# Mamba front: both halves of the convolution on VectorE, and half of the angles' work in the first stage

## The chip, the cores and the metric

The kernel runs on all 8 cores of one Trainium2 chip. Time is device microseconds of the slowest core; the figure that counts is the median of several runs. The program is one launch: each core works on one of four batches, and two cores share a batch only in the last layer, where each does half of the tokens; nothing is exchanged between cores.

## The reference, cut to what matters

Four layers, each `x = x + attention(norm(x)) * silu(ffn(norm(x)))`, on 4 batches of 1024 tokens (L = 1024 per core) and 128 channels. The change lies in the first layer's Mamba block and its expert network, and in the angles that the second layer needs:

```python
# layer 0, attention (Mamba): E = 256 inner channels, 2 halves of 128; DCONV = 4
x = resid * rsqrt(mean(resid**2) + EPS) * norm_w
skip = x @ skip_w.T
x = x @ in_w.T
x = silu(conv1d_depthwise(x, conv_w, padding=[(3, 0)]) + conv_b)
delta = softplus(x @ Wd1.T @ Wd2_w.T + Wd2_b)
Bm, Cm = x @ WB.T, x @ WC.T
... # scan over the tokens with exp(delta * A)
# layer 0, experts: 16 in 4 groups
scores = sigmoid(xf @ router_w.T)
sb = scores + correction_bias
# 2 best groups by the sum of their 2 best, then 4 experts, weights = scores / sum
# layer 1, attention: positions 0..1023
ang = theta * idx
t -> concat([t * cos(ang), t * sin(ang)])
```

## The kernel before, in words

Five engines (TensorE, VectorE, ScalarE, GpSimd and SyncE, which issues the loads) each have a program of their own, written in order by hand and synchronised by semaphores; every engine executes in order. The program is a sequence of stages. Each ends with a barrier of all engines and gets its own buffers and semaphores (`stage`, L44). Channels lie on the 128 partitions and tokens along the free dimension; `CH` = 512 tokens are a chunk (NC = 2), which is one PSUM bank.

**First stage** (`first_norms`, L174). SyncE issues the loads one after another: the first half of x, the averaging matrix, the second half of x, then the other constants, the front's weights (`prefetch`) and, last, three loads for the angles (`Angles.sync_load`): the positions as 128x1024 numbers, theta, and `pick`. TensorE averages x over the channels (L211), VectorE subtracts the mean (L249), ScalarE squares (L229), TensorE averages again (L214), ScalarE takes logarithms and exponentials (L233 to L239), and VectorE multiplies (L254, L258).

**Mamba front** (`mamba_front`, L317). On TensorE: the router's logits (L1507), eight projections for the input and skip paths (L397), the first experts' gate and up products (L423) for k = 0 and 1, then the transposes of the router's weights (L1517), which need VectorE's choice. Then experts 2 to 4, the low product (L406), which needs `xs` of both halves, expert 5, the step products (L414), and experts 6 to 11 with their down products (L433). Steps k = 0 to 3 are the shared experts, 4 to 11 the routed ones. Two PSUM banks (`front`) and four (`ring`) go round.

On VectorE: first `angles.vector_turns` (L138, L140: position times theta, then the number of turns), then the router's choice (`vector_scores`, `vector_top`, L1564 to L1630: some forty small operations in a chain), then `product(k)` (L545: gate times up), the first half's convolution (L563 and three of L565), more products, the softplus' parts (L581, L592), `u` (L594), and, in between, the rest of the angles' reduction (`vector_rest`: L147, three of L150, and the clamp L153), a step after the products of k = 6 and 7. The stage ends with `vector_end` (L160, L161).

On GpSimd: the second half's convolution, four scalings (L375) and three additions (L381), then the routed experts' weighting (L389), which needs `wide`, the weights spread over the partitions by a store to memory and 16 loads back (SyncE, L1487, L1496).

On ScalarE: the evacuation of the projections, `silu(k)` (L466: `mf_sg`), `inputs(h)` (L470: `xs`, after the convolution of half h), the low product's evacuation (L499, L500), the softplus (L506 to L518), the angles' magnitude (L166).

## Time and profile before

| what | us |
|---|---|
| median of three runs | 1203.48 |
| lowest and highest of them | 1200.35, 1227.97 |
| profiled execution: span of the slowest core (core 4) | 1183.6 |
| spans of all eight cores in it | 1172.8 to 1183.6 |
| TensorE, VectorE, ScalarE, GpSimd busy on core 4 | 1030.1, 700.6, 520.9, 284.4 |
| mean granted TensorE clock of core 4 | 0.925 |

The span runs from a core's first to its last instruction; what lies around it (launch and end) is in the run's time and not in the span. The profile gives no total of its own for the execution, so the median stands beside the span. In a timeline row stand the start, the duration (of a whole group, where xN says that N instructions were merged), the engine, the line, the operation, what it writes and reads, and in brackets how long the engine had been idle and what ended that.

### The profile page before, as it was taken

Reading aid. Unit: us, or ns where it says so; the run is one execution under the profiler, and the core shown is the slowest. Engines: PE = TensorE matmul, PEld = TensorE weight load, DVE = VectorE, ACT = ScalarE, POOL = GpSimd, SP = SyncE. Lnnn points to the kernel's source line nnn. Section 1 sums busy time; section 2 is a strip of 40 time slices with the busy share of each in tenths; the row PEclk is TensorE's granted clock in tenths of the full one; section 3 lists DMA queues with packets and bytes.
Section 4 is the critical chain, followed back from the end, with each engine's and each line's share of the span. In section 5 each row is a group of like instructions: output and inputs, shape, how many; then the busy total and the mean of one; then the engine's idle time right before and its main releaser. Section 6 shows DMA issues by size and latency. Waiting matters only on the chain. (4 is left out here: it accounts for less than half of the span.)

```text
span 1183.6 us, 12642 instructions; the slowest of 8 cores (1172.8 to 1183.6 us)
## 1 busy us (share of the span) xinstructions
PE 1030.1 (87%) x4002; PEld 411.9 (35%) x4002; DVE 700.6 (59%) x1203; ACT 520.9 (44%) x895; POOL 284.4 (24%) x421
## 2 busy tenths in 40 slices
PE   7687888888999999999995797999999576899994
PEld 4232222454343444344453221222222142344431
DVE  3778999586343334333335774777785174777723
ACT  5365666513334333433334353566665541144551
POOL 1245676320000000000000622223232010544421
PEclk9887999998998999999997966999998886999997
DMA  5301000212500000000006273000000046700000
GB/s 124 74 0 29 0 1 0 68 59 72 181 1 0 1 1 0 1 1 0 1 1 144 49 147 81 6 5 4 8 5 8 8 143 164 226 1 6 6 6 16
DMA packets 21298, 48.65 MB, mean 41 GB/s; under 512 B 8521, under 2 KB 11402, under 8 KB 19074
## 3 DMA queue, kind: packets, MB, share of 16 engines
q1 hardware_dynamic: 19480, 47.02, 15.7%
q10 hardware_dynamic: 216, 0.66, 0.3%
q8 instruction: 32, 0.52, 0.2%
q0 software_dynamic: 1536, 0.16, 0.1%
q14 instruction: 34, 0.28, 0.1%
HBM read 42.93 MB, written 3.16 MB: 39 GB/s over the span
## 5 line engine op out<-in xcount | busy, mean ns | idle before, releaser
L2535 ACT ACTIVATE a_prob<-a_score 128x512 f32<-128x512 f32 (+3 forms) x384 | 184.7, 547 | 127.4 <-PE a_score L2490 88.5
L1376 DVE TENSOR_TENSOR f_hid<-f_pw,f_sg 128x512 f32<-128x512 f32 x160 | 107.1, 689 | 199.6 <-PE f_pw L1224 100.7
L2580 DVE TENSOR_REDUCE a_mx<-a_ring 128x1 f32<-128x512 f32 x288 | 187.2, 684 | 51.6 <-PE a_ring L2473 50.0
L1317 ACT ACTIVATE f_sg<-f_pg 128x512 f32<-128x512 f32 x162 | 96.2, 597 | 191.4 <-PE f_pg L1264 191.4
L2473 PE MATMUL a_ring<-e_kst,e_qst 72*128 72x512 bf16 x352 | 136.7, 402 | 17.5 <-DMA e_qst<-scratch3q 5.3
L2490 PE MATMUL a_score<-e_qst,e_kst 75*128 75x512 bf16 (+3 forms) x384 | 137.9, 375 | 12.2 <-DMA e_qst<-a_mrow 7.8
L1264 PE MATMUL f_pg<-xn,f_late 128*128 128x512 f32 x216 | 112.3, 602 | 2.9 <-ACT f_sg L1317 2.9
L1233 PE MATMUL f_acc<-f_hid,f_late 128*128 128x512 f32 x216 | 114.2, 612 | 0.0
L1951 POOL MEMSET vst<- 128x2048 f32 x2 | 3.6, 1804 | 417.8 <-POOLq L64 417.8
L2507 PE MATMUL a_acc<-a_prob,vst 128*32 128x512 f32 (+3 forms) x768 | 98.1, 585 | 0.1
L2473 PEld LDWEIGHTS a_ring<-e_kst,e_qst 72*128 72x128 bf16 x352 | 35.3, 101 | 130.7 <-DVE a_mx L2580 62.3
L743 POOL TENSOR_TENSOR ms_hc<-ms_hs,ms_c_sb 128x1024 f32<-128x1024 f32 x31 | 73.0, 2356 | 32.1 <-DVE ms_hs L766 32.1
L1763 PE MATMUL a_ring<-xn_own,e_w 128*128 128x512 f32 x136 | 69.1, 633 | 2.0 <-DVE a_mx L2575 1.3
L1803 DVE SCALAR_TENSOR_TENSOR e_sg<-e_th,a_ring 128x512 f32<-128x512 f32 x42 | 28.9, 688 | 70.3 <-ACT e_th L1789 70.3
L1789 ACT ACTIVATE e_th<-a_ring 128x512 f32<-128x512 f32 x42 | 25.1, 597 | 89.0 <-PE a_ring L1763 84.0
L659 PE MATMUL ms_p_y<-ms_hc,ident 128*128 128x512 f32 x124 | 59.7, 604 | 3.0 <-POOL ms_hc L743 2.2
L710 ACT ACTIVATE ms_decay<-delta,a_neg 128x512 f32<-128x512 f32 x64 | 43.9, 687 | 39.3 <-DVE ms_hs L766 39.2
L1264 PEld LDWEIGHTS f_pg<-xn,f_late 128*128 128x128 f32 x216 | 41.6, 193 | 55.7 <-issue 46.0
L1264 PE MATMUL f_pg<-xn,e_early 128*128 128x512 f32 x108 | 57.9, 620 | 2.3 <-ACT f_sg L1317 2.3
L2490 PEld LDWEIGHTS a_score<-e_qst,e_kst 75*128 75x128 bf16 x384 | 38.0, 101 | 62.4 <-ACT a_prob L2535 21.3
L1832 POOL TENSOR_TENSOR e_hid<-e_prod,wide 128x512 f32<-128x512 f32 x36 | 45.6, 1270 | 51.5 <-DVE e_prod L1813 51.5
L1233 PE MATMUL f_acc<-f_hid,e_early 128*128 128x512 f32 x108 | 57.4, 613 | 0.0
(371 smaller groups left out, 1455.7 us busy)
## 6 DMA issues: line engine op xcount, KB each, us to landing
e_w<-in_e_w SPq DMA_DIRECT2D x10, 768.0 KB, 18.8
f_late<-in_e_w SPq DMA_DIRECT2D x6, 1152.0 KB, 16.2
wide<-table SPq DMA_DIRECT2D x24, 256.0 KB, 11.3
e_early<-in_e_w SPq DMA_DIRECT2D x3, 1152.0 KB, 10.9
wide<-table SPq DMA_DIRECT2D x16, 128.0 KB
e_qst<-scratch2q SPq DMA_DIRECT2D x9, 192.0 KB
e_kst<-scratch2k SPq DMA_DIRECT2D x27, 64.0 KB
e_kst<-scratch3k SPq DMA_DIRECT2D x27, 64.0 KB
```

Source lines behind the costliest of these rows:

```text
L659: mm = pe.matmul(cut(p_y, c), ident[:, :], cut(hc[:, m % BUF, :], c), start=(m % NS == 0), stop=False, skip_group_check=True)
L743: pool.tensor_tensor(hc[:, m % BUF, :], hs[:, m % BUF, :], c_sb[:, m % 2, :], ALU.mult).then_inc(hc_ready, 1)
L1233: pe.matmul(acc[:, :], weight(r, 1), hid[:, k % BUF, :], start=(r == 0), stop=(r == NB - 1)).then_inc(down_mm, 1)
L1264: pe.matmul(pg[:, k % 2, :], weight(r, 0), cut(xn, c), start=True, stop=True).then_inc(gate_mm, 1)
L1317: act.activation(sg[:, k % BUF, :], pg[:, k % 2, :], ACT.Silu).then_inc(sg_ready, 1)
L1376: dve.tensor_tensor(hid[:, k % BUF, :], pw[:, r % QUAD, :], sg[:, k % BUF, :], ALU.mult).then_inc(hid_ready, 1)
L1763: pe.matmul(ring.bank(entry), self.w[:, r, i, :], self.xn[:, c * CH:(c + 1) * CH], start=True, stop=True).then_inc(ring.filled, 1)
L2473: mm = pe.matmul(slot[:, 0:k1 - k0], qst[0:ROWS, h, q0:q0 + P], kst[0:ROWS, h, k0:k1], start=True, stop=True)
L2490: mm = pe.matmul(slot[:, 0:CH - lo], kst[:, h, g * P:(g + 1) * P], qst[:, h, qc * CH + lo:(qc + 1) * CH], start=True, stop=True)
L2507: mm = pe.matmul(acc[32 * hh:32 * hh + 32, lo:CH], vst[:, g, h0 + hh, :], prob[:, g % 2, hh, lo:CH], start=(g == 0), stop=(g == KT - 1), s ...
L2535: act.activation(prob[:, g % 2, hh, lows[g]:CH], score[:, n % NSC, 0:CH - lows[g]], ACT.Exp, scale=scale).then_inc(prob_ready, 1)
L2580: dve.tensor_reduce(mx[:, hh, qt, half:half + 1], slot[:, 0:k1 - k0], AX.X, ALU.max).then_inc(ring.emptied, 1)
```

## The change

It does three things.

- **Convolution:** GpSimd no longer computes the second half. VectorE does both, each as one `tensor_scalar` and three `scalar_tensor_tensor`, the first behind products 0 and 1, the second behind product 2. ScalarE's `inputs(h)` waits for four steps of either half.
- **Angles' data:** the 128x1024 positions are no longer loaded. One load of 128x141 numbers brings 0 to 127, the eight block starts 0, 128, ..., 896, theta and `pick`; it is issued second, behind the first half of x. VectorE adds the two with broadcasts to get the positions.
- **Angles' work:** the positions and the two products with theta stand ahead of the subtractions in the first stage; the turns (now with the subtraction of the rounding constant) and the first part of the reduction behind them. The Mamba front begins with the second part, ahead of the choice; the third part and the clamp follow the products of k = 6 and 7.

```diff
+    def vector_angles(self, dve):
+        step = self.first = Steps(dve, self.steps)
+        dve.wait_ge(self.loaded, 16)
+        shape = [P, self.BLOCK, P]
+        step(dve.tensor_tensor(self.pos[:, :, :], self.small[:, 0:P].unsqueeze(1).to_broadcast(shape),
+                               self.small[:, P:P + self.BLOCK].unsqueeze(2).to_broadcast(shape), ALU.add))
+        for g in range(2):
+            step(dve.tensor_scalar(self.ang[:, g, :], self.pos[:, :, :].rearrange("p a t -> p (a t)"),
+                                   self.theta[:, g:g + 1], None, ALU.mult))
     def vector_turns(self, dve):
+        ang, turns, step = self.ang, self.turns, self.first
+        step(dve.tensor_scalar(turns[:, :, :], ang[:, :, :], 1 / self.TWO_PI, self.MAGIC, ALU.mult, ALU.add))
+        step(dve.tensor_scalar(turns[:, :, :], turns[:, :, :], -self.MAGIC, None, ALU.add))
+        self.take_part(dve, step, self.PART1)
+    def vector_rest(self, dve):
+        step = Steps(dve, self.steps, self.FIRST)
+        self.take_part(dve, step, self.PART2)
+        yield
+        self.take_part(dve, step, self.PART3)
+        yield
+        step(dve.tensor_scalar(self.ang[:, :, :], self.ang[:, :, :], 3.1415925, -3.1415925, ALU.min, ALU.max))
...
                 load(sp, x_in[0], [(cut(x, 0), cut(io["x"], 0))])
+                angles.sync_load(sp)
                 load(sp, average_in, consts[0:1])
...
                 prefetch(sp)
-                angles.sync_load(sp)
...
+                angles.vector_angles(dve)
                 for c in range(NC):
                     dve.wait_ge(x_in[c], 16)
                     dve.wait_ge(mean_mm, c + 1)
                     dve.tensor_tensor(cut(dev, c), cut(x, c), cut(mean, c), ALU.subtract).then_inc(dev_ready, 1)
+                angles.vector_turns(dve)
...
             def _(pool):
-                pool.wait_ge(pad_set, 1)
-                weights.wait_small(pool)
-                wait_inputs(pool, 1)
-                for k in range(NT):
-
-                    out = conv[:, 1, :] if k == 0 else z[:, k % 2, :]
-                    pool.tensor_scalar(out, padded[:, 1, k:k + L], cw[:, 1, k:k + 1], 1.0, ALU.mult, ALU.mult
-                                       ).then_inc(tap_ready, 1)
-                    if k > 0:
-                        pool.wait_ge(tap_ready, k + 1)
-                        if k > 1:
-                            pool.wait_ge(conv_steps[1], k - 1)
-                        pool.tensor_tensor(conv[:, 1, :], conv[:, 1, :], out, ALU.add).then_inc(conv_steps[1], 1)
...
-                    act.wait_ge(conv_steps[h], NT - h)
+                    act.wait_ge(conv_steps[h], NT)
...
                 dve.wait_ge(pad_set, 1)
-                for _ in angles.vector_turns(dve):
-                    pass
+                turns = angles.vector_rest(dve)
+                next(turns)
                 router.vector_scores(dve)
                 router.vector_top(dve)
-                turns = angles.vector_rest(dve)
                 product(0)
                 product(1)
...
+                for h in range(2):
+                    wait_inputs(dve, h)
+                    for k in range(NT):
+                        tap = padded[:, h, k:k + L]
...
+                    product(2 + h)
+                for k in range(4, BEFORE):
                     product(k)
-                next(turns)
```

On VectorE, the end of the first stage and the start of the front (n_: first stage, an_ and trig: angles, mf_: front, e_: router) stood so before:

```order
L249 TENSOR_TENSOR n_dev<-x,n_mean 128x512 x2
L254 SCALAR_TENSOR_TENSOR s<-n_dev,n_weight,n_root 128x512 x2
L258 TENSOR_TENSOR xn<-n_dev,n_root 128x512 x2
...
L548 MEMSET mf_padded 128x2x3
L549 MEMSET mf_one 128x1
L138 TENSOR_SCALAR an_ang<-an_pos,an_theta 128x1024 x2
L140 TENSOR_SCALAR trig<-an_ang 128x2048
L1564 MEMSET e_ones 128x16
L1576 TENSOR_TENSOR e_lin<-e_sc,e_r_bias 128x128
```

and stand so now:

```order
L139 TENSOR_TENSOR an_pos<-an_small 128x1024
L142 TENSOR_SCALAR an_ang<-an_pos,an_small 128x1024 x2
L260 TENSOR_TENSOR n_dev<-x,n_mean 128x512 x2
L148 TENSOR_SCALAR trig<-an_ang 128x2048
L149 TENSOR_SCALAR trig<-trig 128x2048
L153 SCALAR_TENSOR_TENSOR an_ang<-trig,an_ang 128x2048
L266 SCALAR_TENSOR_TENSOR s<-n_dev,n_weight,n_root 128x512 x2
...
L153 SCALAR_TENSOR_TENSOR an_ang<-trig,an_ang 128x2048
L1562 MEMSET e_ones 128x16
L1574 TENSOR_TENSOR e_lin<-e_sc,e_r_bias 128x128
```

Six angle operations moved into the first stage, around the subtractions, and one is left ahead of the choice. On VectorE, from the products behind the choice to the end of the low product's evacuation, before:

```order
L545 TENSOR_TENSOR mf_prod<-mf_ring,mf_sg 128x512 x2
L563 TENSOR_SCALAR mf_conv<-mf_padded,e_cw 128x1024
L565 SCALAR_TENSOR_TENSOR mf_conv<-mf_padded,e_cw,mf_conv 128x1024 x3
L545 TENSOR_TENSOR mf_prod<-mf_ring,mf_sg 128x512 x3
L147 TENSOR_SCALAR trig<-trig 128x2048
```

and now:

```order
L543 TENSOR_TENSOR mf_prod<-mf_ring,mf_sg 128x512 x2
L561 TENSOR_SCALAR mf_conv<-mf_padded,e_cw 128x1024
L563 SCALAR_TENSOR_TENSOR mf_conv<-mf_padded,e_cw,mf_conv 128x1024 x3
L543 TENSOR_TENSOR mf_prod<-mf_ring,mf_sg 128x512
L561 TENSOR_SCALAR mf_conv<-mf_padded,e_cw 128x1024
L563 SCALAR_TENSOR_TENSOR mf_conv<-mf_padded,e_cw,mf_conv 128x1024 x3
L543 TENSOR_TENSOR mf_prod<-mf_ring,mf_sg 128x512 x2
L573 TENSOR_TENSOR mf_rest<-mf_front,parts 32x512 x2
```

Four operations for the second half have come between products 2 and 3, and the angle step behind product 4 is gone. TensorE's and ScalarE's instructions keep their order.

## Rows read from the trace of the kernel before

**Rows 1.** Cores, the longest one: span and mean granted TensorE clock.

```profile
core 4: 1183.6 us, clock 0.925
```

**Rows 2.** Windows, core 4: PE, PEld, DVE, ACT, POOL busy (count), clock, DMA.

```profile
25.70:38.00 12.30, 6.46 (x15) 2.42 (x14) 11.88 (x13) 4.64 (x7) 11.94 (x7) 0.97 0.01 1
...
43.40:48.00 4.60, 4.58 (x13) 2.37 (x14) 4.51 (x5) 1.77 (x3) 0.00 (x0) 0.56 0.09 14
```

**Rows 3.** Timeline of core 4, first stage and the start of the front.

```profile
1.19 0.42 SPq L101 DMA_DIRECT2D average<-in_average  x1
...
3.73 4.00 PE L211 MATMUL n_mean<-x,average 128*128 128x512 f32 x4 [3.73 <-DMA average<-in_average]
...
5.92 0.69 DVE L249 TENSOR_TENSOR n_dev<-x,n_mean 128x512 f32<-128x512 f32 x1 [5.02 <-PE n_mean L211]
...
7.84 0.69 DVE L249 TENSOR_TENSOR n_dev<-x,n_mean 128x512 f32<-128x512 f32 x1 [1.23 <-PE n_mean L211]
...
14.06 1.41 DVE L254 SCALAR_TENSOR_TENSOR s<-n_dev,n_weight,n_root 128x512 f32<-128x512 f32 x2 [5.54 <-ACT n_root L239]
...
17.77 1.93 PE L1507 MATMUL mf_acc<-e_r_w,xn 128*128 128x16 f32 x16 [1.75 <-PEq L64]
```

**Rows 4.** Timeline of core 4, VectorE in the front: angles and choice.

```profile
22.75 1.54 DVE L138 TENSOR_SCALAR an_ang<-an_pos,an_theta 128x1024 f32<-128x1024 f32 x2 [4.86 <-DMA an_pick<-in_a_pick]
...
25.73 0.29 DVE L1576 TENSOR_TENSOR e_lin<-e_sc,e_r_bias 128x128 f32<-128x128 f32 x1
...
28.65 2.09 DVE L1585 TENSOR_TENSOR e_beats<-e_gsum 128x128 f32<-128x128 f32 x1
...
32.03 2.40 DVE L1589 TENSOR_TENSOR e_beats<-e_beats,e_ties 128x128 f32<-128x128 f32 x1
...
35.88 2.13 DVE L1599 TENSOR_SCALAR e_rank<-e_gmask 128x32 f32<-128x32 f32 x1
```

**Rows 5.** Timeline of core 7, VectorE: the first of these operations there.

```profile
26.01 0.29 DVE L1585 TENSOR_TENSOR e_beats<-e_gsum 128x128 f32<-128x128 f32 x1
```

**Rows 6.** Timeline of core 4, GpSimd: the first addition of its convolution.

```profile
28.25 2.35 POOL L381 TENSOR_TENSOR mf_conv<-mf_conv,mf_z 128x1024 f32<-128x1024 f32 x1
```

**Rows 7.** Timeline of core 4, ScalarE and TensorE around the wait.

```profile
32.12 0.60 ACT L466 ACTIVATE mf_sg<-mf_ring 128x512 f32<-128x512 f32 x1 [1.12 <-PE mf_ring L423]
...
43.41 1.88 PE L1517 MATMUL mf_front<-ident,e_weight 128*16 128x128 f32 x8 [10.47 <-DVE e_weight L1630]
...
53.98 3.60 PE L406 MATMUL mf_front<-xs,e_w_low 128*96 128x512 f32 x8
```

**Rows 8.** Timeline of core 4, a convolution half and the second half's `xs`.

```profile
44.60 0.74 DVE L563 TENSOR_SCALAR mf_conv<-mf_padded,e_cw 128x1024 f32<-128x1024 f32 x1
...
45.38 3.93 DVE L565 SCALAR_TENSOR_TENSOR mf_conv<-mf_padded,e_cw,mf_conv 128x1024 f32<-128x1024 f32 x3
...
50.94 1.14 ACT L470 ACTIVATE xs<-mf_conv,e_cb 128x1024 f32<-128x1024 f32 x1
```

**Rows 9.** Timeline of core 4, the end of the front and the scan's start.

```profile
60.36 2.48 POOL L389 TENSOR_TENSOR mf_hid<-mf_prod,wide 128x512 f32<-128x512 f32 x2 [22.39 <-DMA wide<-table]
...
75.41 2.19 ACT L518 ACTIVATE mf_za<-mf_za,mf_one 128x1024 f32<-128x1024 f32 x2
...
75.59 2.28 DVE L150 SCALAR_TENSOR_TENSOR an_ang<-trig,an_ang 128x2048 f32<-128x2048 f32 x1
...
78.91 1.09 ACT L466 ACTIVATE mf_sg<-mf_ring 128x512 f32<-128x512 f32 x2
...
79.17 1.23 DVE L592 TENSOR_TENSOR delta<-mf_z,mf_za 128x1024 f32<-128x1024 f32 x1
...
81.57 0.68 DVE L545 TENSOR_TENSOR mf_prod<-mf_ring,mf_sg 128x512 f32<-128x512 f32 x1
...
93.50 2.35 DVE L161 SCALAR_TENSOR_TENSOR trig<-an_ang,an_pick,trig 128x2048 f32<-128x2048 f32 x1
...
97.47 1.01 PE L644 MATMUL ms_p_b<-parts,sel 96*128 96x512 bf16 x2 [3.91 <-PEq L64]
```

More of the change, by code:

```diff
@@ L118 @@
     MAGIC = 1.5 * 2**23
-    FIRST = 3
+    FIRST, REST = 6, 3
+    BLOCK = L // P
     def __init__(self, io, sb, sem, trig):
         self.io, self.trig = io, trig
-        self.pos, self.theta, self.pick = sb("pos", [P, L]), sb("theta", [P, 2]), sb("pick", [P, 3])
+        self.small = sb("small", [P, P + self.BLOCK + 5])
+        self.theta, self.pick = self.small[:, P + self.BLOCK:P + self.BLOCK + 2], self.small[:, P + self.BLOCK + 2:]
+        self.pos = sb("pos", [P, self.BLOCK, P])
         self.ang, self.turns = sb("ang", [P, 2, L]), trig
@@ L128, in sync_load @@
     def sync_load(self, sp):
-        load(sp, self.loaded, [(self.pos[:, :], self.io["pos"]), (self.theta[:, :], self.io["a1_theta"]),
-                               (self.pick[:, :], self.io["a1_pick"])])
-    def vector_turns(self, dve):
-        ang, turns = self.ang, self.turns
-        step = Steps(dve, self.steps)
-        dve.wait_ge(self.loaded, 48)
-        for g in range(2):
-            step(dve.tensor_scalar(ang[:, g, :], self.pos[:, :], self.theta[:, g:g + 1], None, ALU.mult))
+        load(sp, self.loaded, [(self.small[:, :], self.io["a1_angle"])])
@@ new lines, in vector_turns, with take_part @@
+    def vector_turns(self, dve):
+        ang, turns, step = self.ang, self.turns, self.first
+        step(dve.tensor_scalar(turns[:, :, :], ang[:, :, :], 1 / self.TWO_PI, self.MAGIC, ALU.mult, ALU.add))
+        step(dve.tensor_scalar(turns[:, :, :], turns[:, :, :], -self.MAGIC, None, ALU.add))
+        self.take_part(dve, step, self.PART1)
+    def take_part(self, dve, step, part):
+        step(dve.scalar_tensor_tensor(out=self.ang[:, :, :], in0=self.turns[:, :, :], scalar=-part,
+                                      in1=self.ang[:, :, :], op0=ALU.mult, op1=ALU.add))
@@ L139, in vector_turns @@
+    def vector_rest(self, dve):
+        step = Steps(dve, self.steps, self.FIRST)
+        self.take_part(dve, step, self.PART2)
         yield
-        step(dve.tensor_scalar(turns[:, :, :], ang[:, :, :], 1 / self.TWO_PI, self.MAGIC, ALU.mult, ALU.add))
+        self.take_part(dve, step, self.PART3)
         yield
-    def vector_rest(self, dve):
-        ang, turns = self.ang, self.turns
-        step = Steps(dve, self.steps, self.FIRST)
-        step(dve.tensor_scalar(turns[:, :, :], turns[:, :, :], -self.MAGIC, None, ALU.add))
-        yield
-        for part in (self.PART1, self.PART2, self.PART3):
-            step(dve.scalar_tensor_tensor(out=ang[:, :, :], in0=turns[:, :, :], scalar=-part, in1=ang[:, :, :],
-                                          op0=ALU.mult, op1=ALU.add))
-            yield
-        step(dve.tensor_scalar(ang[:, :, :], ang[:, :, :], 3.1415925, -3.1415925, ALU.min, ALU.max))
+        step(dve.tensor_scalar(self.ang[:, :, :], self.ang[:, :, :], 3.1415925, -3.1415925, ALU.min, ALU.max))
@@ L155, in vector_end @@
     def vector_end(self, dve):
         ang, turns = self.ang, self.turns
-        step = Steps(dve, self.steps, self.FIRST + 5)
+        step = Steps(dve, self.steps, self.FIRST + self.REST)
         dve.wait_ge(self.mag_ready, 1)
@@ L584, in _ @@
                     product(k)
-                    next(turns)
+                    next(turns, None)
                 dve.wait_ge(a_ready, 1)
@@ L2856, in layouts @@
     sine = row // HD % 2
-    o["a1_theta"] = c(rows1(f["L1_attn_theta"].reshape(P)).T)
-    o["a1_pick"] = np.stack([sine - 1, sine, (1 - sine) * (np.pi / 2)], axis=1).astype(np.float32)
+    place = np.concatenate([np.arange(P), np.arange(0, L, P)])
+    o["a1_angle"] = c(np.concatenate([np.broadcast_to(place, (P, place.size)), rows1(f["L1_attn_theta"].reshape(P)).T,
+                                      np.stack([sine - 1, sine, (1 - sine) * (np.pi / 2)], axis=1)],
+                                     axis=1).astype(np.float32))
     o["a1_four"] = (row[:, None] // 16 % 4 == np.arange(4)[None, :]).astype(np.float32)
```

24 lines of the change are left out of this document (9 added, 15 removed).

## The prediction

> **What bounds the kernel now.** I read the cores first. Core 4 has the longest span, 1183.6 us [rows 1]. The median of the three runs, 1203.48 us, lies 19.9 us above it; I keep these 19.9 us as what lies around the span, so that what is taken from core 4's span is taken from the time. Over the whole program TensorE is busy 87% of the span, but the change touches only the first two stages; the next one, the scan, begins at 97.47 us [rows 9]. So only the waits there count.
>
> Next comes TensorE's own timeline in the Mamba front. Its transposes of the router weights start at 43.41 us, after an idle of 10.47 us that ends with VectorE's `e_weight` [rows 7]. TensorE was therefore free at 43.41 - 10.47 = 32.94 us. This is the wait to attack. VectorE's timeline shows two causes. It starts the angles only at 22.75 us, after 4.86 us of idling for the last of three angle loads, then does its angle work, and starts on the scores at 25.73 us [rows 4], though TensorE's logits were done at 17.77 + 1.93 = 19.7 us [rows 3] and ScalarE's sigmoid of them some 0.3 us later. And inside the choice three small operations take 2.09, 2.40 and 2.13 us [rows 4]. On core 7 the first of them, with the same shape, takes 0.29 us [rows 5]: there it ran before GpSimd's convolution had begun. On core 4 GpSimd's add runs from 28.25 to 30.60 us [rows 6], and `e_beats` ends at 28.65 + 2.09 = 30.74 us [rows 4], as if it had been let go by that add's end. The choice takes from 25.73 to about 43.4 us, 17.6 us, mostly for this reason.
>
> **Part 1: the first stage.** SyncE's second load is now the 128x141 angle table, so the averaging matrix and the second half of x are issued one slot later. A slot is some 0.46 us, of which the issue itself is 0.42 us [rows 3]. TensorE began on that matrix at 3.73 us, 2.5 us after its issue [rows 3]. The table takes the same slot and is about as large (72 KB for 64 KB), so I put its landing at 3.9 us. VectorE, which waits for it ahead of its first subtraction, then adds the positions (not in the trace; a one-input operation of 128x1024 takes 0.77 us [rows 4], a two-input one 1.23 us [rows 9]; this one has two inputs, so I take 1.23) and does the two products (1.54): it is free at 6.8 us. The subtraction began at 5.92 us [rows 3] and would now be ready at 6.4, so it goes at 6.8: the stage shifts by 0.5 us (matrix alone) to 1.5 us (table 0.6 late). I take 0.9 us. Behind the second subtraction, which ended at 7.84 + 0.69 = 8.5 us [rows 3] and now ends at 9.0 to 9.4, come three operations on 128x2048: two with one input, at most 1.54 us each by the 1.54 for two of 128x1024 [rows 4], and one of 2.28 us [rows 9], 5.4 in all. They end by 14.8 us at the latest. VectorE idled 5.54 us there, up to 14.06 us, now about 15.0 [rows 3]. They cost nothing; should the table land 1 us later still, some tenths of this cover would be used up.
>
> **Part 2: the choice starts earlier and runs undisturbed.** The front began at 17.77 us [rows 3], now 18.7. One 2.28 us angle step comes first, ending at 21.0; the scores are ready at 20.0 + 0.9, so the choice starts at 21.2 where it started at 25.73. Of its 17.6 us the three blocked rows lose at least 1.80, 2.11 and 1.84 us (0.29 us taken for the clean length of each), 5.75 together; three more blocked ones (the pairs, the ties' product, the mask) bring it to about 8.7 us by the same count. So the weights are there between 21.2 + 17.6 - 5.8 = 33.0 and 30.0 us. TensorE comes free at 32.94 + 0.9 = 33.8 us: either way it no longer waits, and the transposes start at 33.8, 9.6 us earlier. Now the end of TensorE's own first experts is late next.
>
> The row shows an operation held until GpSimd's add ends [rows 4, 6]. The Trainium skill, page "SBUF — State Buffer", section "SBUF: two separate sides", says that VectorE operations with two SBUF inputs or in a two-port mode and GpSimd exclude each other for a whole instruction. By that rule all the 11.9 us that GpSimd is busy with its seven operations [rows 2] could be added to the choice, against the 8.7 us I count from rows; the sum would be the same by both, since either leaves TensorE as the last one.
>
> **Part 3: the second convolution half on VectorE.** The seven GpSimd operations go (off the path except for the blocking), and four VectorE ones come: 0.74 and 3.93 us in three, 4.7 us with their gaps [rows 8]. Queued behind them on VectorE are the experts' products and then ScalarE's `xs` for the second half, which TensorE's low product needs. This chain now decides. ScalarE's second `mf_sg` ends at 32.72 us [rows 7], now 33.6; product 0.7, to 34.3; first half 4.7, to 39.0; product 0.7, to 39.7; second half 4.7, to 44.4; `xs` 0.1 + 1.14 [rows 8], to 45.7. TensorE, given its old 10.6 us from the transposes to the low product [rows 7], is there at 44.4 us, so it waits 1.3 us or, at the full clock, up to 2.5. The row of 43.40 to 48.00 us, behind the 10 us idle, has a granted clock of 0.56, near the lower of the two levels, 1.2 and 2.4 GHz [rows 2], where the whole span has 0.925 [rows 1]; without that idle the matmuls there should run at the upper level, but VectorE's chain hides this gain. The low product took 3.60 us, to 57.58 us [rows 7]. Its first quarter needs only the first half of `xs` and goes ahead; the other 2.7 us end at 48.4. **Gain up to here: 57.6 - 48.4 = 9.2, rounded down to 9.1 us.**
>
> The weights' way through memory moves too: GpSimd's first routed product began 16.95 us after the transposes [rows 7, 9], now 50.7 us. That is 2.3 us after the low product, where it was 2.8: not later, in relation.
>
> **Part 4: the end of the front.** VectorE loses two of the three 2.28 us angle steps there [rows 9], and a 1.2 us one in a gap, which was free. Seen in old times: the logarithms start at 75.41 us, the first half ends at 76.5; `delta` and `u`, 1.23 us each, end at 79.0, the clamp done before; the `mf_sg` for the next product ends at 79.5 [rows 9]. The product on VectorE began at 81.57 us [rows 9], held by the angle steps; it can now begin at 79.5. TensorE's next expert, GpSimd's product and the last two angle operations (to 93.50 + 2.35 = 95.85 us, which end the stage; the scan's first matmul follows at 97.47 [rows 9]) all hang behind it. **Gain 2.0 us;** late next is ScalarE's own chain.
>
> **Sum.** 9.1 + 2.0 = 11.1 us, with the 0.9 us shift already in. 1183.6 - 11.1 + 19.9 = 1192.4 us, 0.9% less. GpSimd also gets one setup instruction ahead of its first scalar product in the next layer; of the one that it had in the front, nothing shows on any wait, so I count it as zero.
>
> **The rivals.** (a) *The choice isn't freed* (chance 0.05). Were something else than GpSimd blocking it, the weights would come at 21.2 + 17.6 = 38.8, and the chain of part 3 would start behind two products at 40.1: `xs` at 51.4, low product at 54.1, a gain of 3.5 + 2.0 = 5.5: 1198.0 us. Against it is core 7's row [rows 5].
> (b) *The clock falls in the new wait* (0.15). TensorE idles 1.3 to 2.5 us before the low product. Should the clock go as at 43.40 us, the 2.7 us there become up to 5.4: gain 11.1 - 2.7 = 8.4: 1195.1 us. For it is the row at 0.56; against, that the idle there was four times as long [rows 2].
> (c) *More comes* (0.15): the shift is 0.5 instead of 0.9, and one later stretch of low clock in the front goes as well. What one is worth, the row at 0.56 shows: 4.58 us of TensorE there would be 2.6 at the upper level, 2.0 less [rows 2]. Gain 11.1 + 0.4 + 2.0 = 13.5: 1190.0 us. Against it, nothing in the change keeps TensorE busier there.
> (d) *Slower* (0.03): the table is late. VectorE executes in order and holds both subtractions for it. The loads of the angles released VectorE at 22.75 us before [rows 4]; if the table with its short rows shared that fate, VectorE would be free at 25.5 us, the second subtraction would end at 26.9 where it ended at 8.5 [rows 3], and the stage would be 18.4 us late in place of 0.9: 1192.4 + 17.5 = 1209.9 us. It decides from a landing at 16.3 us on, where the shift eats the 12.0 us of the rest. Against it, the averaging load in that slot took 2.5 us [rows 3].
>
> **How the numbers follow.** The forecast of 1192.4 us, with its neighbourhood of 10 to 12.5 us gain, has 0.6; (a) to (d) have 0.38; 0.02 is for later stages that fall otherwise. The three runs before differ by 3 us and more, so I widen by that: 1187 to 1199 us takes in (a), (b) and (c). About 2% either way (1179.4 and 1227.6 us) can be told from no change; no case but unforeseen ones reaches it: faster 0.02, same 0.96, slower 0.02.
>
> **What would show it.** Right: the transposes start at 33 to 35 us with little idle before them; `e_beats` takes 0.3 us; the low product waits for `xs` near 45 to 46 us; the scan begins near 86 us instead of 97.5. Wrong: `e_beats` still at 2 us (part 2), the first subtraction later than 7.5 us (part 1), the transposes still waiting for `e_weight`, or a scan that starts after 90 us.

## The result and the profile after

| | median us (runs) | against before |
|---|---|---|
| before | 1205.4 (8) | |
| after | 1193.8 (8) | 0.9887 [0.9864, 0.9910] |
| after, another chip | 1199.7 (9), before 1208.5 (20) | 0.9904 [0.9870, 0.9939] |

By these ratios the change is worth 1.0 to 1.1%, 11.6 to 13.6 us; the forecast was 0.9908 of the median shown, 11.1 us. Both intervals lie below 1, and the gain is well under the 2% that the forecast named for a change that can be told. The ratios leave out the executions in which one die ran over 1% longer than the other at a lower clock (in one of 1288.8 us after, cores 4 to 7 have 0.79 to 0.80) and those over 1.5% above the fastest, so they aren't the quotients of the medians, 0.9903 and 0.9927.

The profiled spans don't show the gain: core 4 has 1190.8 us after for 1183.6 before, the mean of the eight cores is 1187.6 for 1178.7. Only the front is shorter; why the rest is longer comes below, under "Why the times fell more than the front". The profile shows which parts of the sum came true. In the profiled execution of the kernel after, core 0 is the slowest; I read core 4, as in the prediction. First its span, then its first stage on SyncE, VectorE and TensorE, and its choice on VectorE:

```profile
core 0: 1195.4 us, clock 0.909
...
core 4: 1190.8 us, clock 0.913
```

```profile
1.19 0.42 SPq L101 DMA_DIRECT2D an_small<-in_a_angle  x1
...
4.30 1.23 DVE L139 TENSOR_TENSOR an_pos<-an_small 128x1024 f32<-128x1024 f32 x1 [3.40 <-DMA an_small<-in_a_angle]
...
7.14 0.69 DVE L260 TENSOR_TENSOR n_dev<-x,n_mean 128x512 f32<-128x512 f32 x1
...
12.36 2.29 DVE L153 SCALAR_TENSOR_TENSOR an_ang<-trig,an_ang 128x2048 f32<-128x2048 f32 x1
15.17 1.41 DVE L266 SCALAR_TENSOR_TENSOR s<-n_dev,n_weight,n_root 128x512 f32<-128x512 f32 x2 [0.51 <-ACT n_root L249]
...
18.89 2.30 PE L1505 MATMUL mf_acc<-e_r_w,xn 128*128 128x16 f32 x16 [1.77 <-PEq L64]
```

```profile
21.64 0.29 DVE L1574 TENSOR_TENSOR e_lin<-e_sc,e_r_bias 128x128 f32<-128x128 f32 x1 [0.18 <-ACT e_sc L1540]
...
22.91 0.29 DVE L1583 TENSOR_TENSOR e_beats<-e_gsum 128x128 f32<-128x128 f32 x1
...
25.02 0.18 DVE L1597 TENSOR_SCALAR e_rank<-e_gmask 128x32 f32<-128x32 f32 x1
...
30.26 0.29 DVE L1628 TENSOR_TENSOR e_weight<-e_weight,e_recip 128x128 f32<-128x128 f32 x1
```

The table lands at 4.3 us, the first subtraction starts at 7.14, and the router's product 18.89 - 17.77 = 1.1 us later than before [rows 3]. The angle operations behind the subtractions end at 14.65 us, 0.51 before they would be in the way. The choice takes 8.9 us where it took 17.6, and `e_beats` 0.29 us instead of 2.09 [rows 4].

Ahead of the transposes the twelve projections took, before:

```profile
19.55 7.19 PE L397 MATMUL mf_front<-s,e_w 128*128 128x512 f32 x12
```

Now they take 8.51. From there to the low product, on TensorE, ScalarE and VectorE:

```profile
21.03 8.51 PE L395 MATMUL mf_front<-s,e_w 128*128 128x512 f32 x12
...
35.58 1.04 PE L1515 MATMUL mf_front<-ident,e_weight 128*16 128x128 f32 x8
...
44.18 1.02 PE L404 MATMUL mf_front<-xs,e_w_low 128*96 128x512 f32 x2
47.68 4.46 PE L404 MATMUL mf_front<-xs,e_w_low 128*96 128x512 f32 x6 [2.47 <-ACT xs L468]
...
34.92 0.60 ACT L464 ACTIVATE mf_sg<-mf_ring 128x512 f32<-128x512 f32 x1 [1.12 <-PE mf_ring L421]
...
42.52 3.92 DVE L563 SCALAR_TENSOR_TENSOR mf_conv<-mf_padded,e_cw,mf_conv 128x1024 f32<-128x1024 f32 x3
```

The transposes no longer wait, and start 7.8 us earlier than before [rows 7]. Their neighbour in the forecast, the wait for the second half's `xs`, is there with 2.47 us. Behind it six products take 4.46 us. The clock of the windows tells why, before (first fence, the two stretches ahead of the transposes) and after:

```profile
17.00:22.00 5.00, 4.23 (x20) 2.95 (x21) 0.09 (x2) 2.16 (x3) 0.00 (x0) 0.81 0.64 152
22.00:27.00 5.00, 4.74 (x9) 1.39 (x8) 4.04 (x6) 3.20 (x5) 1.22 (x1) 0.85 0.00 0
```

```profile
17.00:22.00 5.00, 3.23 (x19) 2.64 (x18) 3.56 (x8) 1.56 (x2) 0.00 (x0) 0.83 0.15 41
22.00:27.00 5.00, 5.00 (x7) 1.95 (x6) 4.37 (x24) 1.66 (x3) 0.00 (x0) 0.50 0.00 0
...
47.00:53.00 6.00, 5.32 (x9) 2.15 (x10) 1.54 (x3) 3.09 (x6) 1.27 (x1) 0.72 0.50 116
...
56.00:60.00 4.00, 3.29 (x6) 0.91 (x4) 1.82 (x3) 1.86 (x3) 0.16 (x1) 0.73 0.00 0
60.00:64.00 4.00, 4.00 (x5) 1.51 (x5) 1.18 (x2) 1.28 (x2) 0.00 (x0) 0.50 0.00 0
```

The column behind the busy times is the granted clock: 1.00 is 2.4 GHz, 0.50 the lower level, 1.2 GHz; the values between them in these rows are means over a stretch with a fall in it. Up to 64 us it falls three times: ahead of the transposes, at the low product, and at 57 to 64 us behind the step products. The end of the front:

```profile
57.32 3.30 PE L412 MATMUL mf_front<-mf_low,e_w 64*128 64x512 f32 x4 [0.70 <-DVE mf_z L579]
...
71.67 2.19 ACT L516 ACTIVATE mf_za<-mf_za,mf_one 128x1024 f32<-128x1024 f32 x2
...
75.85 0.69 DVE L543 TENSOR_TENSOR mf_prod<-mf_ring,mf_sg 128x512 f32<-128x512 f32 x1 [0.52 <-ACT mf_sg L464]
...
90.35 1.01 PE L642 MATMUL ms_p_b<-parts,sel 96*128 96x512 bf16 x2 [3.91 <-PEq L64]
```

From the logarithms to the next product on VectorE it is 75.85 - 71.67 = 4.18 us (6.16 before, rows 9), from there to the scan 14.50 (15.90). The scan begins 7.1 us earlier than before on this core, 7.7 in the mean of the eight (95.4 to 87.7).

### The profile page after: what moved, and what is told of

Same layout as the page of the kernel before. It is cut to its first block and busy times, and to the rows that moved or that the text cites. A ratio compares the mean times of both kernels' runs of the same rounds, so it can differ in the third digit from the quotient of the medians.

```text
span 1195.4 us, 12636 instructions; the slowest of 8 cores (1183.4 to 1195.4 us)
## 1 busy us (share of the span) xinstructions
PE 1050.6 (88%) x4002; PEld 420.6 (35%) x4002; DVE 697.2 (58%) x1208; ACT 520.4 (44%) x895; POOL 271.3 (23%) x414
## 3 DMA queue, kind: packets, MB, share of 16 engines
q1 hardware_dynamic: 19192, 46.56, 14.9%
## 5 line engine op out<-in xcount | busy, mean ns | idle before, releaser
L2488 PE MATMUL a_score<-e_qst,e_kst 75*128 75x512 bf16 (+3 forms) x384 | 136.4, 371 | 11.9 <-DMA e_qst<-a_mrow 7.5
L1262 PE MATMUL f_pg<-xn,e_early 128*128 128x512 f32 x108 | 61.2, 652 | 3.1 <-ACT f_sg L1315 3.1
L1231 PE MATMUL f_acc<-f_hid,e_early 128*128 128x512 f32 x108 | 62.9, 667 | 0.8 <-DVE f_hid L1374 0.8
L1830 POOL TENSOR_TENSOR e_hid<-e_prod,wide 128x512 f32<-128x512 f32 x36 | 45.7, 1272 | 51.4 <-DVE e_prod L1811 51.3
## 6 DMA issues: line engine op xcount, KB each, us to landing
f_late<-in_e_w SPq DMA_DIRECT2D x6, 1152.0 KB, 15.2
e_early<-in_e_w SPq DMA_DIRECT2D x3, 1152.0 KB, 10.5
```

The costliest lines, as they stand in the source:

```text
L1231: pe.matmul(acc[:, :], weight(r, 1), hid[:, k % BUF, :], start=(r == 0), stop=(r == NB - 1)).then_inc(down_mm, 1)
L1262: pe.matmul(pg[:, k % 2, :], weight(r, 0), cut(xn, c), start=True, stop=True).then_inc(gate_mm, 1)
L2488: mm = pe.matmul(slot[:, 0:CH - lo], kst[:, h, g * P:(g + 1) * P], qst[:, h, qc * CH + lo:(qc + 1) * CH], start=True, stop=True)
```

## The experiments

All times are medians of 6 to 12 runs, all ratios against runs of the kernel before on the same chip: 1208.8 us for `conv_only` to `conv_first`, 1208.5 for `before_again`, `after_again`, `fill10` and `cf28`, 1210.2 for `cf_again`, `cf_step` and `cf28_step`. The columns to the right are read from the profile as means of the eight cores, in us: start of the transposes, of the (last part of the) low product, length from the first step product to the logarithms, start of the scan.

| kernel | us | ratio | transposes | low | to logs | scan |
|---|---|---|---|---|---|---|
| before (first profile) | 1205.4 | | 42.2 | 53.2 | 14.3 | 95.4 |
| after (first profile) | 1193.8 | 0.9887 | 34.7 | 46.8 | 16.4 | 87.7 |
| conv_only | 1200.1 | 0.9927 [0.9899, 0.9955] | 34.1 | 46.4 | 16.2 | 90.0 |
| angles_only | 1204.2 | 0.9957 [0.9931, 0.9984] | 39.4 | 51.0 | 16.1 | 92.6 |
| fill_wait | 1201.5 | 0.9916 [0.9886, 0.9945] | 34.6 | 49.3 | 14.9 | 88.7 |
| conv_first | 1197.4 | 0.9904 [0.9867, 0.9940] | 34.6 | 43.8 | 15.2 | 83.8 |
| before_again | 1208.9 | 0.9996 [0.9963, 1.0028] | 42.2 | 53.5 | 16.7 | 99.2 |
| after_again | 1199.7 | 0.9904 [0.9870, 0.9939] | 34.6 | 46.7 | 15.2 | 86.6 |
| fill10 | 1196.2 | 0.9901 [0.9869, 0.9933] | 34.3 | 46.4 | 16.6 | 87.1 |
| cf28 | 1194.7 | 0.9893 [0.9843, 0.9943] | 33.1 | 43.7 | 15.4 | 84.0 |
| cf_again | 1196.1 | 0.9891 [0.9864, 0.9918] | 34.0 | 43.8 | 16.0 | 84.6 |
| cf_step | 1191.8 | 0.9847 [0.9813, 0.9881] | 34.3 | 44.0 | 13.8 | 82.9 |
| cf28_step | 1192.7 | 0.9865 [0.9837, 0.9893] | 33.3 | 43.7 | 13.8 | 82.5 |
| fill10_step | 1192.5 | 1.0057 [1.0006, 1.0108], see below | 34.5 | 46.6 | 13.8 | 84.4 |

**The two halves of the change apart.** `conv_only` is the kernel before with both convolution halves on VectorE and the angles as they were; `angles_only` is the kernel after with the second half back on GpSimd.

```diff
# conv_only, against before
             def _(pool):
-                pool.wait_ge(pad_set, 1)
...
-                        pool.tensor_tensor(conv[:, 1, :], conv[:, 1, :], out, ALU.add).then_inc(conv_steps[1], 1)
...
+                for h in range(2):
+                    wait_inputs(dve, h)
+                    for k in range(NT):
# angles_only, against after
             def _(pool):
+                pool.wait_ge(pad_set, 1)
...
+                        pool.tensor_tensor(conv[:, 1, :], conv[:, 1, :], out, ALU.add).then_inc(conv_steps[1], 1)
```

> The kernel before with the convolution change alone: both halves on VectorE, GpSimd idle there, the angles as they were. Theory A (GpSimd's operations held up the choice, and TensorE waited for it): e_beats takes 0.3 us, the choice 8.9 us instead of 16.9, the transposes start near 34.5 us (mean over the cores; 42.2 before), the low product waits for xs of the second half until about 46.5, the scan starts near 89 us (95.4 before), and the time falls by about 6 us. Rival B (the choice is long for its own sake, and the gain of the change comes from the angles): the transposes stay at 41 to 42 us, the second half's convolution comes on top, the scan starts at 96 us or later and the time doesn't fall.

> The kernel before with the angles' change alone: the table loaded second, the angles' work in the first stage, GpSimd keeps the second half of the convolution. Theory A: the first stage is 1.0 us longer, the choice starts near 21.9 us instead of 24.9 but is still held up by GpSimd, so that the transposes start near 39 us instead of 42.2; two angle steps less at the end give 1 to 2 us more; the scan starts near 90.5 us and the time falls by 4 to 5 us. Rival B (the angles carry the whole gain): the transposes start at 34 to 35 us and the scan at 88 us. Rival C (GpSimd now begins its convolution at the same moment as the choice and blocks more of it): nothing is gained before the transposes, the scan starts at 93 us or later.

Of `conv_only` the choice on VectorE (core 4), then of `angles_only` (core 4):

```profile
24.90 0.29 DVE L1564 TENSOR_TENSOR e_lin<-e_sc,e_r_bias 128x128 f32<-128x128 f32 x1
...
33.52 0.29 DVE L1618 TENSOR_TENSOR e_weight<-e_weight,e_recip 128x128 f32<-128x128 f32 x1
```

```profile
21.58 0.29 DVE L1586 TENSOR_TENSOR e_lin<-e_sc,e_r_bias 128x128 f32<-128x128 f32 x1
...
22.85 0.29 DVE L1595 TENSOR_TENSOR e_beats<-e_gsum 128x128 f32<-128x128 f32 x1
...
32.93 2.40 DVE L1632 TENSOR_TENSOR e_equal<-e_equal,e_lin 128x128 f32<-128x128 f32 x1
...
36.48 2.40 DVE L1634 TENSOR_TENSOR e_weight<-e_sc,e_above 128x128 f32<-128x128 f32 x1
...
39.68 0.29 DVE L1640 TENSOR_TENSOR e_weight<-e_weight,e_recip 128x128 f32<-128x128 f32 x1
```

Without GpSimd's convolution the choice takes 8.9 us wherever it starts. With it the choice starts 3.3 us earlier than in `conv_only` and ends 6.2 later: GpSimd's work has only moved on to later operations of the choice. That the blocking comes from GpSimd is shown; rival (a) of the prediction is out. The first stage of `conv_only` isn't shifted (first subtraction at 6.28 us in the mean of the cores, before 6.33, after 7.54), so the shift of 1.0 us at the router's product belongs to the angles alone. The two halves' gains at the scan are 5.4 and 2.8 us, where 7.7 came together. `angles_only` was expected near 90.5 us and has 92.6: four of its cores (2, 3, 6, 7) run at a granted clock of 0.81 in the front and start the scan at 95.1 us in the mean, the other four at 90.2. By those four the angles alone gain 5.2 us, so the halves overlap, and that 5.4 and 2.8 nearly add up says nothing.

**Filling TensorE's wait.** `fill_wait` puts twenty 128x128 products between the two parts of the low product, `fill10` ten. Their results are overwritten.

```diff
                     for h in range(2):
+                        if c == 0 and h == 1:
+                            front.wait_free(pe, ("low", 1))
+                            keep_clock(pe, front.bank(("low", 1)), weights.experts[:, 0, 0, :], 10)
                         pe.wait_ge(xs_ready, h + 1)
```

> The changed kernel with 20 more 128x128 matmuls of TensorE into a free bank in its wait for xs of the second half. On three of eight cores of the changed kernel's profile the rest of the low product took 4.3 us instead of 2.8 behind that 2.5 us wait. Theory A (the granted clock falls in that wait): with the filling every core has 2.8 us there and the scan starts 0.5 to 1 us earlier in the mean over the cores; the time is 0 to 1 us less. Rival B (the fall comes from elsewhere, for instance from the load of the other cores): as many cores as before have 4.3 us and nothing changes, or the scan starts later because the filling ends behind xs.

> Ten products on a free bank in TensorE's wait for the second half's inputs (2.3 us by the 0.23 us of one in the run with twenty), so that the engine has no idle time of over 1 us there and isn't kept longer than before. Theory 1 (the clock falls for the wait): the granted clock stays 1.00 from 44 to 56 us on all cores, the second part of the low product starts at the same 46.8 us in the mean and takes 2.8 us on every core where three of eight had 4.3; the scan starts 0.5 to 0.8 us earlier than in the kernel after. Theory 2 (what delays it isn't the clock): the second part takes as long as before on those cores and the scan starts where it did, near 87.7.

Twenty were too many: they outlast the wait. On the six cores that aren't at 0.81 the last part of the low product starts 5.3 us behind the first one, for 3.5 in the kernel after, so it is 1.8 us late; with cores 4 and 5, at 0.81, the mean in the table is 2.5 late. The six products take 2.74 us on the six cores, and these start the scan at 86.7 us in spite of the delay, as five of them have the short 13.7 us to the logarithms. With ten, on TensorE (core 4):

```profile
45.09 2.39 PE L107 MATMUL mf_front<-e_ew 128*128 128x128 f32 x20
47.73 2.81 PE L407 MATMUL mf_front<-xs,e_w_low 128*96 128x512 f32 x6 [0.25 <-ACT xs L471]
```

The six products take 2.81 us at the same place where they took 4.46, and 2.81 or 2.82 on all eight cores. So the clock is what made them long, and the fill cures it. Yet the scan starts at 87.1, no earlier than after by more than executions differ: the length to the logarithms went to 16.6 us, since the fall behind the step products stayed. Theory 1 held for the low product and not for the scan; the 0.5 to 0.8 us aren't seen, and the 1.00 that it expected up to 56 us ends earlier on five cores (0.84 to 0.97 over 44 to 56 us).

**Removing the wait instead.** `conv_first` puts each half's convolution ahead of its half's products.

```diff
-                product(0)
-                product(1)
                 weights.wait_small(dve)
                 for h in range(2):
                     wait_inputs(dve, h)
...
-                    product(2 + h)
+                    product(2 * h)
+                    product(2 * h + 1)
```

> The changed kernel with the first half's convolution ahead of products 0 and 1 (VectorE idles 3.3 us there for TensorE), and the second ahead of products 2 and 3. Theory A (from the choice to the low product VectorE's chain decides): the first convolution begins at 30.5 us instead of 36, xs of the second half is there near 42.5 instead of 47, the low product is then set by TensorE (third expert behind product 2), ends near 47 instead of 50, and the scan starts 2.5 to 3 us earlier than the changed kernel's 87.7. Rival B (TensorE's own queue decides, VectorE's chain is cover): the low product moves by less than 1 us or comes later, since experts 2 to 4 wait for products 0 to 2, and the scan starts at 87 to 89 us.

The low product is one piece of eight matmuls, 2.9 us earlier than its last part was, and the scan starts 4.0 us earlier than in the first profile of after, somewhat more than expected. The times don't show it: 0.9904 and, as `cf_again`, 0.9891, with after at 0.9887 and 0.9904. Of the versions with both halves of the change none so far is told apart from after by its time. Two executions of one changed kernel differ by about 1 us at the scan too: 87.7 and 86.6 for after, 83.8 and 84.6 here.

**The clock ahead of the transposes.** `cf28` is `conv_first` with four more filler products at the end of the first stage.

```diff
-CLOCK_STEPS, CLOCK_TAIL, CLOCK_SCAN, CLOCK_FIRST = 8, 16, 16, 24
+CLOCK_STEPS, CLOCK_TAIL, CLOCK_SCAN, CLOCK_FIRST = 8, 16, 16, 28
```

> As conv_first (each half's convolution ahead of its half's products), with 28 filler products at the end of the first stage for 24, which take 0.9 us more in a wait of 2.0 us ahead of the router's product. Theory 1 (that wait makes the clock fall at 18 to 27 us on some cores, and so TensorE comes free late): the granted clock is 1.00 there, TensorE starts its first ring product near 30.2 instead of 31.1 us in the mean, and the scan starts near 83.0 instead of 83.8, the time near 0.990 of before. Theory 2 (the clock falls for another reason, or the fall is not what makes it late): the fall is there as before, and the ring product starts at 31.1; the scan at 83.8.

Its core 0, on TensorE, has no fall there:

```profile
11.62 6.42 PE L107 MATMUL n_mean<-average 128*128 128x128 f32 x56
18.89 1.93 PE L1504 MATMUL mf_acc<-e_r_w,xn 128*128 128x16 f32 x16 [0.85 <-PEq L64]
20.67 5.59 PE L395 MATMUL mf_front<-s,e_w 128*128 128x512 f32 x12
```

The twelve projections take 5.59 us, where they took 8.51 on the fully slowed core above. Four cores of eight keep 1.00 at 17 to 27 us, where none did in `conv_first` and two did in `cf_again`; the first ring product starts at 29.7 us in the mean, for 31.1 and 30.6. The low product doesn't move (43.7 for 43.8): `conv_first` is bound by VectorE's chain, and not by TensorE, as its expectation had it for the low product. So Theory 1 is right on the clock, on four cores, and wrong on the scan, which stayed at 84.0.

**Why the times fell more than the front.** In the first pair of profiles the front gained 7.7 us, the times 13.6. I took both kernels again on one chip.

> The kernel before, taken once more with the kernel after on one chip, to see whether the times fell by more than the front did because later stages gained too. Theory A (only the front gained): the profiled front is as in the first profile, scan start near 95.4 us in the mean of the cores, and what lies behind it (span less scan start) is the same as in the kernel after to 3 us. Theory B (the earlier front also changes later stages): what lies behind the scan start is some 5 us longer here than in the kernel after. Theory C (the front itself varies): the scan start is 98 us or more here. Ratio against itself 1.000 within 0.003.

> The kernel after, beside the run before_again. Theory A: scan start near 87.7 us in the mean, 7.7 us earlier than before_again, and a time some 8 us below it. Theory B: the time some 12 us below it, the rest behind the scan start shorter by some 4. Either way ratio 0.987 to 0.993.

The kernel before now starts its scan at 99.2 us, 3.8 later than in its first profile, and the pair differs by 12.6: Theory C. Rows of one core in each (`before_again` core 1, then `after_again` core 1):

```profile
50.00:97.00 47.00, 44.15 (x74) 16.56 (x72) 27.74 (x28) 24.87 (x31) 14.40 (x8) 0.73 0.18 44
140.00:190.00 50.00, 47.33 (x115) 16.62 (x114) 50.00 (x45) 31.33 (x43) 35.58 (x16) 0.81 0.00 0
290.00:340.00 50.00, 48.99 (x147) 20.89 (x148) 15.56 (x25) 19.86 (x30) 0.00 (x0) 0.94 0.45 150
```

```profile
50.00:97.00 47.00, 33.67 (x72) 11.22 (x71) 33.77 (x31) 28.47 (x36) 21.91 (x11) 0.86 0.10 19
140.00:190.00 50.00, 40.19 (x114) 13.82 (x114) 50.00 (x45) 31.93 (x44) 36.13 (x16) 1.00 0.00 1
290.00:340.00 50.00, 50.00 (x105) 18.20 (x104) 13.86 (x22) 13.12 (x22) 0.00 (x0) 0.81 0.38 127
```

There is a steady granted clock of 0.81, between the two levels, in stretches of tens of us; the same work keeps TensorE busy 47.3 us of 50 at 0.81 and 40.2 at 1.00. In `before_again` all eight cores have it at 140 to 190 us, and already from 53 us in the front; in `after_again` none has it so early, but six of eight at 290 to 340. The Trainium skill, page "TensorE: Matmul & The Clock Gate", section "Part 1: The HAM clock gate", tells of a limiter of the peak current that takes a whole die to 13/16 of the clock, which is 0.8125. The level agrees; the reach doesn't, in these profiles: in `angles_only` cores 2, 3, 6 and 7 stand at 0.81 at 140 to 190 us and the other four at 1.00, in `fill_wait` cores 4 and 5 alone. Over whole executions the slowest core's mean clock is 0.884 in `before_again` (median of nine runs) and 0.910 in `after_again` (five).

What lies behind the scan's start is in the profile some 10 us longer after (1096.7 for 1086.2 us in the mean), though the slowest core's span is 1193.0 for 1202.0. The clock at 290 to 340 us sorts this. In the fourteen profiles 20 cores have 0.94 or more there, and the rest behind the scan's start takes them 1075.8 to 1088.0 us; the other 92 have 0.79 to 0.81 and take 1095.7 to 1111.0. On either side the two kernels agree: 1083.2 us in the first profile of before and 1083.0 on the two such cores of `after_again` without the stretch, 1100.6 on two cores of `before_again` and 1101.3 on six of `after_again` with it. TensorE is busy for nearly all of the 50 us there, so its clock counts; at 140 to 190 us it is VectorE that is busy 50.00 us of 50, and the six cores of `before_again` that have 0.81 only there and in the front take 1081.4. Both cases stand side by side in one profile, that of `fill10_step` (the kernel after with fillers, below), cores 1 and 4:

```profile
core 1: 1160.3 us, clock 0.948
...
core 4: 1190.8 us, clock 0.915
```

```profile
290.00:340.00 50.00, 50.00 (x133) 19.84 (x132) 19.72 (x30) 15.54 (x28) 0.00 (x0) 1.00 0.12 37
```

```profile
290.00:340.00 50.00, 50.00 (x109) 18.54 (x108) 14.81 (x23) 13.05 (x23) 0.00 (x0) 0.81 0.30 99
```

So at a like clock what the change gains in the profiles is the front's gain and nothing more, and a stretch at 0.81 behind it goes with about 20 us more (1101.8 for 1082.2 in the mean), which is more than the whole change brings. What the times show beyond the front comes from where these stretches fall. Whether the change causes that stays open: at 290 to 340 us two of the 16 cores in the two profiles of before have 0.79 to 0.81, but 90 of the 96 in the twelve others, `angles_only` among them. At 140 to 190 us ten of the eleven profiles without GpSimd's convolution have no core at 0.81 and `fill_wait` has two; of the three with it `before_again` has eight, `angles_only` four, and the first profile of before none.

**The fall behind the step products.** `cf_step` is `conv_first`, again run as `cf_again`, with three fillers (0.7 us) where TensorE waits 0.7 us for a bank; `cf28_step` has them on `cf28`.

```diff
                 for h, c in halves:
+                    if (h, c) == (1, 0):
+                        ring.wait_free(pe, ("gate", BEFORE + 1))
+                        keep_clock(pe, ring.bank(("gate", BEFORE + 1)), weights.experts[:, 0, 0, :], 3)
                     step_product(h, c)
```

> conv_first once more (each half's convolution ahead of its half's products), as the base of the next two. The scan starts near 83.8 us in the mean of the cores; from the first step product to the logarithms 15.2 us, which is made up of cores near 14.3 (granted clock 1.00 from 50 to 64 us) and cores near 16 (a fall to 0.50 at 53 to 60). Ratio 0.987 to 0.993 of before.

> conv_first with three filler products (0.7 us) between the step products of the first and the second half, where TensorE waits 0.7 us for a bank. Theory 1 (the two short waits at the step products let the clock fall): the granted clock stays 1.00 from 50 to 64 us on all cores, the step products to the logarithms take 14.3 to 14.5 us on every core, and the scan starts near 83.0. Theory 2 (one wait so short isn't what decides, the clock falls for the whole of the work there): falls to 0.50 at 53 to 60 us as before on about half of the cores, 15.2 us in the mean, the scan near 83.8.

> cf_step with 28 for 24 filler products at the end of the first stage. Theory 1: TensorE is free near 29.7 us, which VectorE's chain hides (low product at 43.7 as in cf28), and the scan starts as in cf_step. Theory 2 (an execution's early falls and later falls go together): fewer falls at 53 to 60 us than in cf_step, and a scan some 0.5 us earlier.

TensorE on core 1, `cf_again` and then `cf_step`:

```profile
49.16 1.98 PE L412 MATMUL mf_front<-mf_low,e_w 64*128 64x512 f32 x4
51.85 3.35 PE L412 MATMUL mf_front<-mf_low,e_w 64*128 64x512 f32 x4 [0.70 <-DVE mf_z L578]
55.13 3.78 PE L421 MATMUL mf_ring<-xn,e_ew 128*128 128x512 f32 x4
```

```profile
49.66 1.98 PE L412 MATMUL mf_front<-mf_low,e_w 64*128 64x512 f32 x4
51.57 0.94 PE L107 MATMUL mf_ring<-e_ew 128*128 128x128 f32 x6
52.44 1.98 PE L412 MATMUL mf_front<-mf_low,e_w 64*128 64x512 f32 x4
54.35 1.98 PE L421 MATMUL mf_ring<-xn,e_ew 128*128 128x512 f32 x4
```

With the fill all sixteen cores of the two runs take 13.77 or 13.78 us to the logarithms, where `cf_again` has 13.69 to 17.03; the clock is 1.00 from 50 to 64 us on each. The scan starts at 82.9, and the time is the best measured: 1191.8 us, 0.9847 [0.9813, 0.9881], `cf_again` beside it 0.9891 [0.9864, 0.9918]. The two intervals overlap, so it is the timeline that shows the gain. The four further fillers add nothing that can be told, and whether early and late falls go together isn't decided by them.

**The kernel after with both fills**, its order of work unchanged:

> The kernel after, with the ten fillers in the wait for the second half's inputs and the three between the step products, its order of work unchanged. If the two falls of the clock are all that the front lost behind the low product, every core takes 5.3 us from the second part of the low product to the step products and 13.8 us from there to the logarithms (the kernel after: 5.9 and 16.4 in the mean), and the scan starts near 84.3 us in the mean of the cores, where the kernel after has 87.7 and the forecast was 86; ratio 0.985 to 0.989 of before. If something else takes them, one of the two lengths stays where it was and the scan starts after 86.

It does what the expectation's first case says, on every core: 5.3 us, 13.77 or 13.78 us, the scan at 84.4 in the mean. Its ratio did not: 1.0057 [1.0006, 1.0108] where 0.985 to 0.989 was expected. It rests on three executions here and two of eleven of before, at 1183.1 and 1187.7 us, whose slowest cores have mean clocks of 0.928 and 0.926; the slowest cores of the three here have 0.912 to 0.917. The medians of all are 1192.5 and 1209.2 us. So the kernel before at the higher clock is faster than the changed kernel at the lower: the time alone doesn't show this change, and this group speaks neither for nor against it.

## Where the prediction was right and where it wasn't

The predicted time, 1192.4 us, lies 1.4 us from the median of the first runs (1193.8), inside the range; but the agreement is better than the steps, and in part luck. Rival (b)'s 1195.1 us is as near, so the time doesn't decide between them. By the prediction's own signs the scan on core 4, at 90.35 us, is past the 90 that would show it wrong, the mean of the cores, 87.7, isn't; the first subtraction, with its sign at 7.5 us, comes at 7.14 on core 4 and 7.54 in the mean. On core 4 the front's sum came out at 7.1 us instead of 11.1:

| term | forecast | core 4 |
|---|---|---|
| shift of the first stage | 0.9 | 1.1 |
| end of the choice | 30.0 to 33.0 | 30.6 |
| transposes start | 33.8 | 35.6 |
| wait for `xs` | 1.3 to 2.5 | 2.5 |
| last part of the low product takes | 2.7 | 4.5 |
| gain to the low product's end | 9.1 | 5.4 |
| from there to the logarithms | 0 | -1.7 |
| logarithms to the next product | 2.0 | 2.0 |
| from there to the scan | 0 | 1.4 |

- **Part 1 held.** The table took 3.1 us from its issue and VectorE was free 0.3 us later than said. Rival (d) was far off. The three operations behind the subtractions, costed at nothing, cost nothing, with 0.5 us of cover left.
- **Part 2 held** in its first half, and the experiments show its reason. Of the choice's 17.2 us in the mean of the cores 8.9 are left, so GpSimd took 8.3, near the 8.7 counted from rows and not the 11.9 that the whole of GpSimd's busy time would be (by the rule quoted there from the Trainium skill, "SBUF — State Buffer", section "SBUF: two separate sides", the rows agree in kind: an operation is held, 2.40 us in `angles_only` for one that takes 0.29). The mis-sized term was "TensorE comes free at 32.94 + 0.9 = 33.8": I shifted its old time, and the clock in the projections ahead of it was another, 0.50 for 0.85 at 22 to 27 us. They took 8.51 us for 7.19, and with the router's product 1.7 us more.
- **Part 3:** chain and wait were right, 2.0 us late with TensorE (47.7 us for 45.7). Rival (b) came true here, on this core and two others of eight: 4.46 us for 2.7. I gave it 0.15, and named only the low product, as if a fall could sit only there.
- **Part 4:** the 2.0 us are exact, 6.16 to 4.18 us. 1.4 more came behind them. Before, TensorE waited for that product and its matmuls ran slowed:

```profile
82.31 2.08 PE L423 MATMUL mf_ring<-xn,e_ew 128*128 128x512 f32 x2 [1.62 <-DVE mf_prod L545]
```

  Now the four matmuls of this kind start together and take 1.98 us. `conv_only`, with the old angles, has 5.9 and 11.6 us for the two lengths (logarithms to product, product to the last angle operations), `angles_only` 4.2 and 10.6 (before has 6.2 and 11.6 in the mean of the cores, after 4.2 and 10.5), so both gains belong to the angles. The 1.7 us lost ahead of them are the fall behind the step products: fills at the two places bring the scan to 84.4 us, 11.0 earlier than in the first profile of before. That is the size of the forecast's 11.1, but not its sum: 7.4 us come up to the low product's end instead of 9.1, 0.5 from there to the logarithms, 2.0 to the product and 1.1 behind it. As changed, the kernel gives 3.3 us of it back to the clock.
- **What lies around the span** was wrong: not 19.9 us. In every run that lists both, the time is 1.7 to 1.9 us more than the longest span. The profiled execution of before was then one of about 1185 us, 18 below the median, with no core at 0.81 at 140 to 190 or 290 to 340 us, and I transferred its spans to a median of other executions. What clock those had isn't known; on another chip the slowest core of before had 0.884 in the mean, for 0.925 in that profile. The end figure came out near all the same, by luck: the 0.81 in the front of before, with which on one chip the two scans' starts lie 12.6 us apart, and the 20 us that go with a stretch behind the front are in no term of the sum.

## What to carry to other kernels

Small VectorE operations in a chain paid here for a large GpSimd operation beside them: 0.29 us became 2.4, so compare the same shape on a core or a moment without it. A start that is taken over from an old trace has its clock in it; when a change shifts waits about, price the matmuls behind each wait at both levels of the clock, and look at short waits too. A filler product into a free bank is worth trying at each TensorE wait ahead of a bound chain, no longer than the wait: twenty made the low product 1.8 us late where ten cost nothing. And before two profiles' spans are compared, compare their clocks stretch by stretch.

## What the runs showed of the hardware

- A wait of 0.70 us between two groups of step products, filled, kept the clock at 1.00 over 50 to 64 us on all 24 cores of three profiles. Unfilled, in `cf_again`, seven of eight cores have 0.76 to 0.88 there, which at 0.50 makes 3.4 to 6.7 us of low clock, and the fill shortened the way to the logarithms by up to 3.3 us. The wait alone doesn't decide: in the first profile of before five of eight cores kept 13.7 us with it unfilled.
- The granted clock also stood at 0.81 for tens of us, over 140 to 190 us on all cores of `before_again` and over 290 to 340 on most profiles after. Where part of a chip had it in a profile, it came on pairs of cores (2 and 3, 4 and 5, 6 and 7), not on a die. Over 290 to 340 us it goes with some 20 us more behind the scan's start, 1095.7 to 1111.0 for 1075.8 to 1088.0 us; over 140 to 190, where VectorE is the busy engine, with none.
- What lies behind the scan's start took 1076 to 1105 us from core to core in `before_again` alone. Beside that, a gain of ten is found in the timeline; the time of one execution can't confirm it.
